# Second attention: a third pair of P rows, E's row in two loads, and output store and x reload in separate steps

## The diff under test

- The split of a quarter of P into high and low goes round three pairs of buffers, where it went round two. A new tile `third_row` holds the third pair, and ScalarE's wait before it writes a pair is for the transposes of three quarters ago.
- From tile 18 on, the stored part of E is loaded in two DMAs. The first 2048 columns are loaded one step ahead (`load_first`), once the first two quarters of tile t-2 have been split, and the rest at the start of step t as before. VectorE waits for whichever of the two a piece needs.
- The output store of tile t-3 is issued at i = 4 of step t, and the reload of its `xr` buffer at i = 8, where both stood together at i = 6 with a wait for the store between them.
- In steps 1 and 2 ScalarE does the copies `save` and `unload` of the first chunk before the first half of the exponential.

```diff
--- before.py
+++ after.py
@@ -1348,6 +1348,9 @@
     m = Map(nc, k.neg_at + 4 * IC * 2)
     xr = m("xr", [P, 2, D], FP32, 4)
     bias = m("bias1", [P, D], FP32, 4)
+    third = m("third_row", [P, 2, QC], F16, 2)
+    halves = [(high_row[:, 0, :], low_row[:, 0, :]), (high_row[:, 1, :], low_row[:, 1, :]),
+              (third[:, 0, :], third[:, 1, :])]
     assert m.at <= nc.sbuf_usable_end, m.at
     m = Map(nc, k.f12_at)
     e_col = m("e_col", [P, 2, IT, P], FP32, 4)
@@ -1363,6 +1366,7 @@
     pT_in = [sem(f"a1_pT_in{i}") for i in range(4)]
     e_stored = [sem(f"a1_e_stored{i}") for i in range(2)]
     e_in = [sem(f"a1_e_in{i}") for i in range(2)]
+    e_first = [sem(f"a1_e_first{i}") for i in range(2)]
     x_in = [sem(f"a1_x_in{i}") for i in range(2)]
     o_out = [sem(f"a1_o_out{i}") for i in range(2)]
 
@@ -1371,7 +1375,7 @@
     out_r = out.rearrange("(t p) d -> p t d", p=P)
     e_r = e_dram.rearrange("(t p) n -> p t n", p=P)
     eT_r = e_dram.rearrange("(c i p) n -> p c i n", i=IT, p=P)
-    LEFT = NC
+    LEFT, APART = NC, 18
 
     def computed(t):
 
@@ -1419,23 +1423,22 @@
                 c = (t // IT + i) % NC
                 sp.dma_start(neg[:, i % 4, :], bf_r[:, t, c * IC:(c + 1) * IC]).then_inc(neg_in[i % 4], 16)
 
-            def rows(t):
-
-                u = t % 2
+            def store_rows(t):
+                sp.wait_ge(s["norm_done"], t + 1)
+                sp.dma_start(out_r[:, t, :], xr[:, t % 2, :]).then_inc(o_out[t % 2], 16)
+
+            def load_rows(t):
                 if t >= 2:
-                    sp.wait_ge(s["norm_done"], t - 1)
-                    sp.dma_start(out_r[:, t - 2, :], xr[:, u, :]).then_inc(o_out[u], 16)
-                    sp.wait_ge(o_out[u], (t - u) * 8)
-                if t < NT:
-                    sp.dma_start(xr[:, u, :], x1_r[:, t, :]).then_inc(x_in[u], 16)
+                    sp.wait_ge(o_out[t % 2], t // 2 * 16)
+                sp.dma_start(xr[:, t % 2, :], x1_r[:, t, :]).then_inc(x_in[t % 2], 16)
 
             def turn_p(t, q):
 
                 sp.wait_ge(s["lo"], t * 4 + q + 1)
                 if t:
                     sp.wait_ge(s["pv"], (t - 1) * NC + 2 * q + 2)
-                for a, part in enumerate((high_row, low_row)):
-                    sp.dma_start_transpose(pT[:, q, a, :, :], part[:, q % 2, :]).then_inc(pT_in[q], 16)
+                for a, part in enumerate(halves[(t * 4 + q) % 3]):
+                    sp.dma_start_transpose(pT[:, q, a, :, :], part).then_inc(pT_in[q], 16)
 
             def load_e(t):
 
@@ -1446,7 +1449,13 @@
                 if t >= 2:
 
                     sp.wait_ge(s["lo"], (t - 1) * 4)
-                sp.dma_start(pr[:, t % 2, 0:t * P], e_r[:, t, 0:t * P]).then_inc(e_in[t % 2], 16)
+                first = N // 2 if t >= APART else 0
+                sp.dma_start(pr[:, t % 2, first:t * P], e_r[:, t, first:t * P]).then_inc(e_in[t % 2], 16)
+
+            def load_first(t):
+
+                sp.wait_ge(s["lo"], (t - 2) * 4 + 2)
+                sp.dma_start(pr[:, t % 2, 0:N // 2], e_r[:, t, 0:N // 2]).then_inc(e_first[t % 2], 16)
 
             def store_turned(t, i):
                 n, rows = TURN[t, i], turned_rows(t, i)
@@ -1468,14 +1477,20 @@
                         store_turned(t, i - 1)
                     if i % 2 and t:
                         turn_p(t - 1, i // 2)
-                    if i == 6 and t:
-                        rows(t - 1)
-            for q in range(3):
-                turn_p(NT - 1, q)
-            rows(NT - 1)
+                    if i == 4 and t >= 3:
+                        store_rows(t - 3)
+                    if i == 3 and APART <= t + 1 < NT:
+                        load_first(t + 1)
+                    if i == 8 and t:
+                        load_rows(t - 1)
+            turn_p(NT - 1, 0)
+            turn_p(NT - 1, 1)
+            store_rows(NT - 3)
+            turn_p(NT - 1, 2)
             turn_p(NT - 1, 3)
-            rows(NT)
-            rows(NT + 1)
+            load_rows(NT - 1)
+            store_rows(NT - 2)
+            store_rows(NT - 1)
             for u in range(2):
                 sp.wait_ge(o_out[u], NT // 2 * 16)
                 sp.wait_ge(e_stored[u], 16 * ((len(TURNS) + 1 - u) // 2))
@@ -1593,11 +1608,11 @@
                 u = t % 2
 
                 act.wait_ge(s["exp_done"], t * 2 + 1 + q // 2)
-                if q >= 2:
-                    act.wait_ge(pT_in[q - 2], t * 32 + 32)
+                if q >= 3:
+                    act.wait_ge(pT_in[q - 3], t * 32 + 32)
                 elif t:
-                    act.wait_ge(pT_in[q + 2], t * 32)
-                nc.scalar.activation(high_row[:, q % 2, :], pr[:, u, q * QC:(q + 1) * QC], ACT.Copy
+                    act.wait_ge(pT_in[q + 1], t * 32)
+                nc.scalar.activation(halves[(t * 4 + q) % 3][0], pr[:, u, q * QC:(q + 1) * QC], ACT.Copy
                                      ).then_inc(s["hi"], 1)
 
             def deviation(t):
@@ -1607,12 +1622,14 @@
 
             for t in range(NT + 1):
                 for i in range(NC + 1):
-                    if i == 0 and t:
+                    if i == 0 and t >= 3:
                         exps(t - 1, 0)
                     if (t, i) in TURN:
                         save(t, i)
                     if (t, i - 1) in TURN:
                         unload(t, i - 1)
+                    if i == 0 and 0 < t < 3:
+                        exps(t - 1, 0)
                     if i == 1 and t:
                         exps(t - 1, 1)
                     if i in HIGH_AT and t:
@@ -1637,7 +1654,10 @@
                     e = logit_bank[CHUNK[t, c] % NB][:, cols]
                 else:
 
-                    dve.wait_ge(e_in[u], (t + 1) // 2 * 16)
+                    if t >= APART and at < N // 2:
+                        dve.wait_ge(e_first[u], (t - APART) // 2 * 16 + 16)
+                    else:
+                        dve.wait_ge(e_in[u], (t + 1) // 2 * 16)
                     e = row
                 nc.vector.tensor_tensor_reduce(out=row, in0=e, in1=neg[:, i % 4, cols], scale=1.0,
                                                scalar=-3.3e38, op0=ALU.add, op1=ALU.max,
@@ -1661,8 +1681,9 @@
             def low(t, q):
                 u = t % 2
                 dve.wait_ge(s["hi"], t * 4 + q + 1)
-                nc.vector.tensor_tensor(out=low_row[:, q % 2, :], in0=pr[:, u, q * QC:(q + 1) * QC],
-                                        in1=high_row[:, q % 2, :], op=ALU.subtract).then_inc(s["lo"], 1)
+                high, low = halves[(t * 4 + q) % 3]
+                nc.vector.tensor_tensor(out=low, in0=pr[:, u, q * QC:(q + 1) * QC], in1=high, op=ALU.subtract
+                                        ).then_inc(s["lo"], 1)
 
             def coef(t):
                 u = t % 2
```

## The program it belongs to

```python
x = layernorm(x + gnn0(x, adj, ...))
# second layer
node_att = softmax(x @ node_w, axis=0)
h = x @ edge_w
e = where(adj > 0, h @ h.T, -9e15)          # 4096 x 4096, symmetric before the mask
p = softmax(e, axis=1)
x = layernorm(x + (adj * node_att * p) @ (x @ weight) + bias)
```

## Where the time went without the edit

| what | value |
|---|---|
| median of three runs | 2498.29 us |
| profiled execution, its own time | 2494.48 us |
| its span in the trace | 2492.5 us |
| TensorE busy | 2402.2 us (96%) |
| VectorE, ScalarE, GpSimd busy | 1687.2, 1481.4, 252.7 us |
| mean granted TensorE clock | 0.988 |
| HBM traffic over the span | 110 GB/s |

### Profiler output for the unedited kernel

How to read it: one execution, slowest core, us unless ns; L and a number is a source line. 1 busy time by engine, 2 the same in 40 slices (tenths; PEclk the granted TensorE clock), 3 DMA queues, 4 the chain that set the end, 5 groups by cost and what they waited for, 6 DMA issues and landing times. The chain is left out here.

```text
span 2492.5 us, 62559 instructions
## 1 busy us (share of the span) xinstructions
PE 2402.2 (96%) x23650; PEld 1648.3 (66%) x23650; DVE 1687.2 (68%) x4815; ACT 1481.4 (59%) x2353; POOL 252.7 (10%) x301
## 2 busy tenths in 40 slices
PE   7788999999999999999999999999999999999998
PEld 3343999999999999999744445454545444444443
DVE  7768999999999999999965233343334444454553
ACT  2348888888888888887533344344444444445442
POOL 0000000000000000000000021111112212332331
PEclk9889999999999999999999999999999999999999
DMA  7955474848383848463154165565776777888886
GB/s 209 286 145 123 132 188 117 209 126 211 124 206 123 200 131 196 135 140 110 31 143 94 56 146 137 130 154 134 160 162 155 172 176 187 198 200 216 207 206 146
DMA packets 753776, 393.75 MB, mean 158 GB/s; under 512 B 485800, under 2 KB 713648, under 8 KB 751536
## 3 DMA queue, kind: packets, MB, share of 16 engines
q1 hardware_dynamic: 749232, 382.91, 62.1%
q10 hardware_dynamic: 4352, 8.39, 1.1%
HBM read 182.46 MB, written 91.29 MB: 110 GB/s over the span
## 5 line engine op out<-in xcount | busy, mean ns | idle before, releaser
L957 PE MATMUL bank<-xs,mask 128*128 128x129 f16 (+1 forms) x16384 | 971.6, 220 | 22.8 <-DVE mask L1061 22.8
L957 PEld LDWEIGHTS bank<-xs,mask 128*128 128x128 bf16 x16384 | 953.0, 97 | 41.7 <-issue 30.0
L993 ACT ACTIVATE sign<-f2b,f 128x512 bf16<-128x512 f32 x1024 | 669.8, 713 | 155.0 <-DVE mask L1061 147.2
L1544 PE MATMUL bank<-v,pT 128*128 128x512 f16 x3072 | 694.0, 381 | 3.2 <-DMA pT<-low_row 3.2
L1061 DVE TENSOR_SCALAR mask<-sign,qm 128x512 bf16<-128x512 bf16 x2048 | 600.0, 346 | 12.1 <-PE bank L957 0.7
L1544 PEld LDWEIGHTS bank<-v,pT 128*128 128x128 f16 x3072 | 301.2, 98 | 340.3 <-issue 6.8
L1517 PE MATMUL bank<-hT 128*128 128x512 f16 (+3 forms) x1728 | 367.1, 362 | 2.7 <-PEq L1156 2.7
L1051 DVE TENSOR_TENSOR sign<-sign,aT 128x1024 bf16<-128x1024 bf16 x512 | 349.6, 683 | 7.3 <-ACT sign L993 7.3
L1642 DVE CUSTOM_DVE_ANT_0 pr<-bank,neg 128x512 f32<-128x512 f32 (+3 forms) x144 | 93.0, 646 | 342.8 <-PE bank L1517 342.5
L1579 ACT ACTIVATE e_row<-bank 128x512 f32<-128x512 f32 (+2 forms) x136 | 75.9, 558 | 407.6 <-DVE cmax L1642 407.5
L1664 DVE TENSOR_TENSOR low_row<-pr,high_row 128x1024 f16<-128x1024 f32 x128 | 162.9, 1273 | 224.2 <-ACT high_row L1600 224.1
(11 more groups left out here) (151 smaller groups left out, 1392.2 us busy)
## 6 DMA issues: line engine op xcount, KB each, us to landing
stage<-in_adj_dram SPq DMA_DIRECT2D x128, 512.0 KB, 4.3
adj_scratch<-row_bf SPq DMA_DIRECT2D x128, 256.0 KB, 2.6
neg<-adj_scratch SPq DMA_DIRECT2D x256, 128.0 KB, 2.6
e_scratch<-e_col SPq DMA_DIRECT2D x112, 256.0 KB, 2.3
x_in<-in_x_dram ACTq DMA_DIRECT2D x16, 512.0 KB, 5.5
y_scratch<-x_in SPq DMA_DIRECT2D x32, 256.0 KB, 4.3
f2b<-f_scratch SPq DMA_DIRECT2D x32, 256.0 KB, 4.4
y<-y_scratch SPq DMA_DIRECT2D x8, 1024.0 KB, 5.7
```

The source lines that it names most:

```text
L957: op = nc.tensor.matmul(slot(h % 2, i), mask[:, t4, br, it * P:(it + 1) * P], xs[:, h, bass.ds(q * 4 + t4, 1), br, pt, 0:XW].rearrange("p ...
L993: last = nc.scalar.activation(sign[:, q % 2 * 2 + u, j, :], f2b[:, h % 2, :], ACT.Sign, bias=k.f12[:, h, bass.ds(q * 4 + 2 * u + j, 1)])
L1544: last = nc.tensor.matmul(bank[6 + t % 2][:], pT[:, g // 2, a, g % 2 * 4 + j, :], v[:, b, g * 4 + j, :], start=(g == 0 and j == 0 and a == b),
```

## Measured

New time over old: 0.9966, so close to no change.

| | before | after |
|---|---|---|
| median of seven runs | 2499.52 us (2497.8 to 2501.16) | 2491.38 us (2484.94 to 2493.56) |
| ratio, 95% interval | | 0.9966 (0.9954 to 0.9977) |
| profiled execution, its span | 2494.48, 2492.5 us | 2491.38, 2489.3 us |
| first logits matmul starts at | 1402.32 us | 1404.33 us |
| from there to the first value product | 57.15 us | 60.76 us |

The kernel is 0.34% faster, some 8 us. The profiled execution of before lies under all seven timed ones, and the untouched part ahead of the stage took 2.0 us longer in the one of after, so the two spans differ by 3.2 us only. The last four rows are read inside the stage and are the ones to compare. A value product is the product of a tile's P with the values. The rows say two things: the late part gained 8.8 us, the early part lost.

What follows compares the result with a forecast made beforehand. The prediction took TensorE to bound most of the second attention, with losses in two places only. Late idle 7 us, early copies 4 us and clock 1 us summed to -12 us: 2486 us, range 2478 to 2495 us.

Steps and rivals of the forecast that it cites:

- late part: Second attention, 2350 to 2450 us and the 100 us before: claimed to give back 7 us of TensorE's idle.
- early part: Start of the second attention, 1350 to 1450 us: TensorE waits 5.9 us for copies; some 4 us claimed back.
- late saving: Near the end of the second attention: most of 9 us of TensorE idle returns, counted as 7 us.
- main term: In the loop of the other engines late in the second attention: halving the load of E saves about 4 us.
- TensorE bounds most of the stage, and nothing moves there: Most of the second attention: TensorE is the bound, and nothing this change moves can show there.
- The queue's wait for the output store: Late loop, ahead of the last transposes: the wait of 2.33 us is taken out, about -2.5 us.
- The halved load: Late loop: the load of E, about 8.4 us, is halved, about -4 us.
- The loop near 21 us, under TensorE's own work, so that TensorE bounds again: Late second attention: the loop of the other engines, 27.4 us between loads, falls near 21 us, below TensorE's work.
- The new order of ScalarE in steps 1 and 2: Start of the second attention: it gives back some 4 us of TensorE's 5.9 us wait for copies out of transposes.
- A better clock: Claimed to add about 1 us to the saving; no place in the kernel is named.
- The rival, that the early load delays the transposes: From tile 18 on: TensorE held 0.7 us in each of 14 steps, ending near 2508 us; slower given 0.07.

## Review

### Why the late saving came out and its main term did not

The main cause of the measured gain is the wait that went out of the transfer queue. Before, the queue stored a tile's output, waited for it to land, reloaded the buffer and only then issued the last transposes of the step and the next load of E. Now the store is issued four positions ahead of the reload and has landed when the reload asks. That part alone on the kernel of before took 2483.26 us where the kernel of before took 2498.12 us beside it (ratio 0.9938, 0.9919 to 0.9957); the whole change with that part undone took 2498.57 us (ratio 1.0004, 0.9992 to 1.0015). Adding nothing but a wait for the store to the whole change brought 2502.54 us (ratio 1.0014). Before, the queue's own waits had this row (2240 to 2480 us; total us, times, longest):

```profile
SPq L1430 <- DMA out_dram<-xr: 18.3, 9, 2.6
```

That is 2.0 us in each turn of the loop, from one load of E at the head of a step to the next. With store and reload apart and nothing else changed, a turn fell from 27.3 to 25.7 us (mean of the last seven), and the stretch from the first value product (a tile's P times the values) to the end of the last from 1027.5 to 1015.0 us.

Point by point:

- **TensorE bounds most of the stage, and nothing moves there.** Right: tiles 0 to 24 take the same time within 0.02 us before and after the change.
- **The queue's wait for the output store, forecast at 2.5 us per turn.** Right in kind and near in size (2.0 us measured). It was given as the smaller of two terms, and it is the whole gain.
- **The halved load, forecast at 4 us per turn.** This step failed. The part of E that is loaded at the head of a step did shrink, but what was taken out came back in the same queue, and nothing is saved. With the load in one piece and all else as in the change, the kernel has the same ratio to before, 0.9965 against 0.9966. In the traces the split costs 3 to 4 us. The stretch of the value products takes 1018.6 us with the whole change, 1018.4 without its third pair of buffers and 1017.5 with the old order in steps 1 and 2; with the load in one piece it takes 1014.7 us, and 1015.0 with the separated store alone. The timed runs do not settle that cost, as each ratio is known to some 3 us either way. The landing times show where it comes from. The transfers from 2235 to 2450 us with the separated store alone (issue, size, median us to landing):

```profile
out_dram<-xr SPq DMA_DIRECT2D x9, 256.0 KB, 3.2
...
pr<-e_scratch SPq DMA_DIRECT2D x1, 1984.0 KB, 8.3
...
pT<-high_row SPq DMA_TRANSPOSE x34, 3.9
```

and with the whole change:

```profile
pr<-e_scratch SPq DMA_DIRECT2D x8, 1024.0 KB, 5.9
...
out_dram<-xr SPq DMA_DIRECT2D x9, 256.0 KB, 6.7
...
pr<-e_scratch SPq DMA_DIRECT2D x1, 960.0 KB, 5.7
...
pT<-high_row SPq DMA_TRANSPOSE x22, 4.2
```

  For the last tile, the half that is left takes 5.7 us where the whole took 8.3, so 2.6 us are saved and not 4. The early half takes another 5.9 us in the middle of the step, ahead of the store (3.2 to 6.7 us) and of the transposes that TensorE waits for; one of those, issued behind the last early load, took 6.81 us to land and made a new stall of TensorE of 4.2 us. The Trainium skill, DMA: Bandwidth & Descriptors, section Queues, rings and completion order, says that each DMA engine takes the descriptors of one queue in ring order; the store's landing time behind the early load agrees.
- **The loop near 21 us, under TensorE's own work, so that TensorE bounds again.** Wrong: a turn is 26.4 us after the change and 25.7 us in the best kernel tried, while tiles 26 to 31 need 20.7 to 23.0 us of TensorE. The loop still ends last there, and 5.5 us of idle remain. The forecast named a DMA share of 0.87 but used it only to cut the total; bytes moved to another place of such a queue still pass through it.
- **The third pair of buffers.** The forecast gave it no term, and no reason for that. The runs show none: without the third pair the change has a ratio of 0.9972 against 0.9966, and the time between the value products is 1018.4 us against 1018.6.
- **The new order of ScalarE in steps 1 and 2, forecast at -4 us.** Wrong in sign: TensorE's waits there rose from 5.9 to 8.0 us, and putting the old order back makes them 6.0 (the ratio is then 0.9954, within the noise of 0.9966). ScalarE, before, in step 1 (start, duration, what):

```profile
1428.97 2.09 ACT L1569 ACTIVATE pr<-pr,st,small 128x2048 f32<-128x2048 f32 x1
...
1431.14 0.38 ACT L1579 ACTIVATE e_row<-bank 128x256 f32<-128x256 f32 x1
...
1434.86 0.38 ACT L1589 ACTIVATE e_col<-bank 128x256 f32<-128x256 f32 x1
1435.12 2.09 ACT L1569 ACTIVATE pr<-pr,st,small 128x2048 f32<-128x2048 f32 x1
```

  and after:

```profile
1434.55 0.38 ACT L1594 ACTIVATE e_row<-bank 128x256 f32<-128x256 f32 x1 [2.06 <-DVE cmax L1662]
1434.83 2.08 ACT L1584 ACTIVATE pr<-pr,st,small 128x2048 f32<-128x2048 f32 x1
...
1440.49 0.38 ACT L1604 ACTIVATE e_col<-bank 128x256 f32<-128x256 f32 x1
1440.75 2.09 ACT L1584 ACTIVATE pr<-pr,st,small 128x2048 f32<-128x2048 f32 x1
```

  Before, the exponential filled the time in which ScalarE would have waited for the mask anyway. Now ScalarE first waits those 2.06 us for the mask, and the exponential stands between the two copies that TensorE's next transposes need: from `e_row` to `e_col` it takes 5.9 us (1434.55 to 1440.49) where it took 3.7 us (1431.14 to 1434.86).
- **A better clock, forecast at 1 us.** Too small: without its idle, the stretch of the value products fell from 1017.3 to 1013.2 us, so 4.1 us are clock.
- **The rival, that the early load delays the transposes.** It was given as a way to lose 0.7 us in each of 14 steps. The mechanism is real, and the 3 to 4 us of the traces are its cost, but in the last tiles only; from tile 18 to 24 TensorE had room for it. The forecast weighed it against the wrong gain.

So the late part came out, 8.8 us in the traces against 8 forecast, and that is luck: the terms are others. The wait alone gives 12.5 us, and the split load takes some 4 of them back. By kind, 4.7 us are idle where 7 were forecast, and 4.1 us are clock where 1 was. The early part was forecast at -4 us and cost 2.1 us of idle. That is why the forecast of -12 us lay beyond the measured -8 us.

### What to carry to other kernels

In a queue that issues in order, a wait for one's own transfer is paid by every transfer behind it: put other issues between a store and the reload of its buffer before making any transfer smaller. Splitting a load and sending one half early only moves its bytes; where the queue is near 0.9 busy, look at what stands behind the early half. And before moving work from one place in an engine's program to another, ask what the engine would have done in the old place: work that fills a wait is free.

### What the runs showed of the hardware

A stall of TensorE of 2 to 4 us mostly cost about 1.5 to 2.7 us more than itself, by a lower clock afterwards. The traces of before, after and the six other kernels have twelve stalls of 2.0 to 4.2 us behind the first value product. Behind ten of them the mean granted clock of the next 3 us was 0.50 to 0.71; behind two, of 2.14 and 2.35 us, it was 1.00. Without idle, the stretch of the value products takes 1011.6 to 1011.8 us in the three kernels where no stall lowered the clock, 1013.2 us in the kernel after and 1014.3 us with the old order in steps 1 and 2, each with one that did, and 1017.3 us in the kernel before with three.

Granted clock (the column ahead of the DMA share) in the kernel before, in a stall of 2.6 us and in the stretch behind it:

```profile
2371.30:2373.90 2.60, 0.03 (x1) 0.03 (x1) 2.46 (x7) 2.50 (x4) 1.35 (x2) 1.00 0.90 232
2373.90:2376.90 3.00, 3.00 (x9) 1.25 (x10) 1.28 (x2) 2.79 (x3) 0.00 (x0) 0.53 0.30 108
```

That tile took 26.75 us where it takes 22.25 without a stall: 2.59 us of idle and 1.9 us of clock. The Trainium skill, TensorE: Matmul & The Clock Gate, section What's actually happening, gives two levels, 1.2 and 2.4 GHz; a mean of 0.53 behind the stall is nearly all at the lower one, and agrees. It does not follow every stall: with the third pair of buffers left out of the change TensorE stood idle for 2.35 us and went on at the full clock:

```profile
2333.00:2335.40 2.40, 0.05 (x2) 0.04 (x1) 1.67 (x3) 0.69 (x2) 0.00 (x0) 1.00 1.00 244
2335.40:2338.40 3.00, 3.00 (x16) 1.62 (x17) 0.04 (x1) 2.98 (x4) 1.28 (x1) 1.00 1.14 265
```

So two executions with the same idle can differ by some 2 us for each stall. What was not tried: the separated store together with nothing but an early load issued behind the transposes, which would tell whether the place of the early half or its bytes cost the 3 to 4 us seen in the traces.
